# A recommendation tower on one core: compact loads and PSUM operands in the prologue, the last four steps in eight units of 128 rows, and a new order of the last unit

## The diff under test

The loads of the prologue are reordered: `ids` come first on SyncE's queue, the list for the one-hots goes over ScalarE's queue, and x follows behind the first two index lists. The dense context and its weights come as one 96 x 512 tile in place of 128 x 3072, are split into three bf16 parts there with two intermediate results in PSUM, go to DRAM once, and are laid out from there by 17 small loads. The first x transpose moves behind one-hot 8, the second to one-hot 42; the split's subtractions stand behind one-hots 28 and 33. Unit 0's transpose of e stands ahead of the last lookups, and its spreads wait for one kept bank each. Step 4 is split in two, so there are 12 units. In the last unit the spreads and contractions stand ahead of more of the older unit's layers. The second layer runs over the first half of h1 for both output halves, then over the second half.

```diff
-X1_AFTER = 12
+X0_AFTER, X1_AFTER = 8, 42
+DENSE_LEFT_AFTER, DENSE_LOW_AFTER = 28, 33
+FIRST_E_AFTER = NCH - 4
-WHOLE = 5
+WHOLE = 4
...
+        dense = prod[0:DROWS, dense_f:dense_f + DB]
+        dense_part = prod[0:DROWS, dense_f + DB:dense_f + DB + 3 * DB // 2].bitcast(BF16).rearrange("p (k n) -> p k n", k=3)
+        dense_whole, dense_rest = bank[5][0:DROWS, 0:DB], bank[6][0:DROWS, 0:DB]
...
@@ SyncE @@
-            sp.dma_start(idx_flat[:], T["small_ids"].rearrange("t (a n) -> (t a) n", a=96 // NDENSE)).then_inc(idx_in, 16)
             sp.dma_start(ids[:, 0:SUB], ids_rows[:, 0:SUB]).then_inc(ids_in[0], 16)
+            sp.dma_start(small[:], T["alpha_and_tables"]).then_inc(small_in, 16)
+            sp.dma_start(const[:], T["const"]).then_inc(const_in, 16)
+            sp.dma_start(ids[:, SUB:], ids_rows[:, SUB:]).then_inc(ids_in[1], 16)
+            sp.dma_start(vectors[:], T["vectors"]).then_inc(vectors_in, 16)
+            for n in range(2):
+                sp.wait_ge(idx_all[n], 16)
             load_x_nat(0)
...
+            for a in range(DENSE_BLOCKS + WEIGHT_BLOCKS):
+                sp.dma_start(dense[D * a:D * a + D], T["dense_and_weights"][0:D, DB * a:DB * a + DB]).then_inc(dense_in, 16)
             store_x_t(0)
             load_x_nat(2)
-            sp.dma_start(dense_w, T["dense_and_weights"]).then_inc(dense_in, 16)
             sp.wait_ge(x_t_out[0], 16 * X_GROUPS)
             for c in range(3):
                 load_x(c, 0)
+            sp.wait_ge(dense_low, 1)
+            sp.dma_start(dense_dram, dense_part).then_inc(dense_out, 16)
+            load_dense_parts()
...
@@ ScalarE @@
+            act.dma_start(idx_flat[:], T["small_ids"].rearrange("t (a n) -> (t a) n", a=96 // NDENSE)).then_inc(idx_in, 16)
+            act.wait_ge(idx_cast, 1)
+            act.dma_start(idx_dram.rearrange("t (a n) -> (t a) n", a=96 // NDENSE), idx_flat16[:]).then_inc(idx_out, 16)
...
-                nc.scalar.activation(dense_parts[:], dense_w, ACT.Copy).then_inc(dense_cast, 1)
+                nc.scalar.activation(dense_part[:, n], dense if n == 0 else dense_rest, ACT.Copy).then_inc(dense_cast, 1)
...
@@ VectorE @@
-            dve.wait_ge(zeroed, 3)
-            transpose_x(0)
...
-            def dense_less(n, out, done):
-                dve.wait_ge(dense_cast, n + 1)
-                for cols, factor in ((slice(0, B), pick[:, n:n + 1]), (slice(B, B + N1), pick[:, 2 + n:3 + n]), (slice(B + N1, DW), -1.0)):
-                    nc.vector.scalar_tensor_tensor(out=out[:, cols], in0=dense_parts[:, cols], scalar=factor, in1=dense_w[:, cols],
-                                                   op0=ALU.mult, op1=ALU.add).then_inc(done, 1)
+            def dense_less(n):
+                dve.wait_ge(dense_cast, n + 2)
+                if n == 0:
+                    nc.vector.tensor_tensor(dense_rest, dense_whole, dense_part[:, 0], ALU.subtract).then_inc(dense_left, 1)
+                else:
+                    nc.vector.tensor_tensor(dense_part[:, 2], dense_rest, dense_part[:, 1], ALU.subtract).then_inc(dense_low, 1)
...
@@ TensorE @@
             def spread_e(u, c):
-                if u > 0:
+                if u == 0:
+                    pe.wait_ge(oh_kept, 4 * (NPAIR - 1) + c + 1)
+                else:
                     pe.wait_ge(prod_ready, NPIECE * (u - 1) + min(2 * (c + 1), NPIECE))
...
             def second_layer(u):
-                for m in range(2):
-                    for c in range(N1 // P):
-                        if m == 0 and c % 2 == 0:
-                            emptied(f"a{c // 2}", u)
+                for half in range(2):
+                    emptied(f"a{half}", u)
+                    for m in range(2):
+                        for c in (2 * half, 2 * half + 1):
...
+                if n == FIRST_E_AFTER:
+                    pe.wait_ge(c_ready, 4)
+                    transpose_e(0)
...
             transpose_last(0)
+            first_layer(0, LAST - 1)
+            spread_e(LAST, 0)
+            first_layer(1, LAST - 1)
             transpose_last(1)
-            first_layer(0, LAST - 1)
-            first_layer(1, LAST - 1)
-            spread_e(LAST, 0)
             second_layer(LAST - 1)
             spread_e(LAST, 1)
             contract(0, LAST)
-            third_layer(LAST - 1)
             contract(1, LAST)
             transpose_last(2)
             contract(2, LAST)
             spread_e(LAST, 2)
             dense_layer(0, LAST)
             contract(3, LAST)
+            third_layer(LAST - 1)
             contract(4, LAST)
```

More of the change, by code:

```diff
@@ L65 @@
 LOW = slice(4 * D, 6 * D)
+LOW_2 = slice(4 * D, 5 * D)
+DB = 512
+DENSE_BLOCKS, WEIGHT_BLOCKS = B // DB, N1 // DB
+DROWS = (DENSE_BLOCKS + WEIGHT_BLOCKS) * D
 DW = B + 2 * N1
@@ L110, in uses_of @@
     if u == LAST:
-        return [("e0", u), ("e1", u)] + layers + [("e2", u), ("a0", u), ("a1", u)]
+        return [("e0", u), ("e1", u), ("b", u - 1), ("e2", u), ("a0", u), ("y", u - 1), ("a1", u)]
     return layers
@@ L125, in emptied_in @@
     if u == LAST:
-        return [("e0", u), ("e1", u), a0, a1, b, y, ("e2", u)]
+        return [("e0", u), a0, a1, ("e1", u), b, ("e2", u), y]
     return [a0, a1, b, y]
@@ L189, in interaction_tower @@
         al = prod[:, sel_a_f:sel_a_f + al_f].rearrange("p (k d r) -> p k d r", k=NPIECE, d=DD)
-        dense_w = prod[:, NPR * HALF_H * W - DW:]
+        dense_f = (NPR - 1) * HALF_H * W
+        dense = prod[0:DROWS, dense_f:dense_f + DB]
+        dense_part = prod[0:DROWS, dense_f + DB:dense_f + DB + 3 * DB // 2].bitcast(BF16).rearrange("p (k n) -> p k n", k=3)
         idx2 = [x[:].bitcast(F16).rearrange("p (t b) -> p t b", b=B) for x in (x0_odd, x1_odd, x2_odd)]
@@ L217, in interaction_tower @@
         gathered_last = [sem(f"gathered_last{c}") for c in range(3)]
-        dense_in, dense_cast, dense_left, dense_ready = sem("dense_in"), sem("dense_cast"), sem("dense_left"), sem("dense_ready")
+        dense_in, dense_cast, dense_left, dense_low = sem("dense_in"), sem("dense_cast"), sem("dense_left"), sem("dense_low")
+        dense_out, dense_ready = sem("dense_out"), sem("dense_ready")
         small_hi, small_left, small_mid, small_lo = (sem(n) for n in ("small_hi", "small_left", "small_mid", "small_lo"))
@@ L238, in interaction_tower @@
         idx_dram = nc.dram_tensor("idx16", [NDENSE, B], F16, kind="Internal").ap()
+        dense_dram = nc.dram_tensor("dense_by_part", [DROWS, 3, DB], BF16, kind="Internal").ap()
         x_dram = nc.dram_tensor("x_by_f", [STEPS, XT * P, W], F32, kind="Internal").ap()
@@ L264, in load_x @@
                 sp.dma_start(xp[c][s % 2][:], src.to_broadcast([rows, times, HALF_H * W])).then_inc(x_in[c][s % 2], 16)
-            sp.dma_start(idx_flat[:], T["small_ids"].rearrange("t (a n) -> (t a) n", a=96 // NDENSE)).then_inc(idx_in, 16)
-            sp.dma_start(ids[:, 0:SUB], ids_rows[:, 0:SUB]).then_inc(ids_in[0], 16)
-            load_x_nat(0)
-            sp.dma_start(const[:], T["const"]).then_inc(const_in, 16)
-            sp.dma_start(small[:], T["alpha_and_tables"]).then_inc(small_in, 16)
@@ L271, in _, with load_dense_parts @@
[L271 to L276, removed]
+            def load_dense_parts():
+                sp.wait_ge(dense_out, 16)
+                by_feature = dense_dram.rearrange("(a f) k n -> f k a n", f=D)
+                for n, (part, w_part) in enumerate(DENSE_PARTS):
+                    rows = dense_parts[D * n:D * n + D]
+                    sp.dma_start(rows[:, 0:B].rearrange("f (a n) -> f a n", n=DB), by_feature[:, part, 0:DENSE_BLOCKS]).then_inc(dense_ready, 16)
+                    sp.dma_start(rows[:, B:B + N1].rearrange("f (a n) -> f a n", n=DB), by_feature[:, w_part, DENSE_BLOCKS:]).then_inc(dense_ready, 16)
+                sp.dma_start(dense_parts[LOW_2, B + N1:].rearrange("f (a n) -> f a n", n=DB), by_feature[:, 2, DENSE_BLOCKS:]).then_inc(dense_ready, 16)
@@ L277, in _ @@
+            for n in range(2, NDENSE):
                 sp.dma_start(idx[n], idx_dram[n:n + 1, :].to_broadcast([P, B])).then_inc(idx_all[n], 16)
-                if n == 1:
-                    sp.dma_start(vectors[:], T["vectors"]).then_inc(vectors_in, 16)
             sp.dma_start(sel_a_flat, T["sel_a"]).then_inc(sel_a_in, 16)
             sp.dma_start(sel_o_sb[:], T["const_b"][:, B_SO:B_SO + NOT * P]).then_inc(sel_o_in, 16)
+            load_x_nat(1)
+            for a in range(DENSE_BLOCKS + WEIGHT_BLOCKS):
+                sp.dma_start(dense[D * a:D * a + D], T["dense_and_weights"][0:D, DB * a:DB * a + DB]).then_inc(dense_in, 16)
@@ L287, in _ @@
                 load_x(c, 0)
-            store_x_t(1)
-            load_x_nat(3)
-            sp.wait_ge(x_t_out[1], 16 * X_GROUPS)
+            sp.wait_ge(dense_low, 1)
+            sp.dma_start(dense_dram, dense_part).then_inc(dense_out, 16)
+            load_dense_parts()
             for c in range(3):
@@ L294, in _ @@
                 sp.wait_ge(oh_ready[last % NOH], last // NOH + 1)
```

(80 more changed lines are left out.)

## The computation

```python
e = stack([tbl_t[ids[:, t]] for t in range(16)], axis=1)          # 2048 x 16 x 16
A = repeat(r_x0, 16, axis=1)                                      # 2048 x 624 x 16
Bm = repeat(e, 39, axis=2).reshape(2048, 624, 16)
z = einsum('bnh,bnd,nk,khd,kd->bkh', A, Bm, alpha, w, hv[..., 0]) # 2048 x 16 x 16
h = concatenate([z.reshape(2048, 256), dense_ctx], axis=1)        # 2048 x 272
h = maximum(h @ W_top1 + b_top1, 0)                               # 512 wide
h = maximum(h @ W_top2 + b_top2, 0)                               # 256 wide
y = h @ W_top3                                                    # 2048 x 1
```

## Where the time went without the edit

| what | value |
|---|---|
| median of 3 runs | 231.86 us |
| the profiled execution: its time, its span | 229.84 us, 228.0 us |
| busy share of the span: PE, DVE, POOL, ACT | 86%, 67%, 69%, 25% |
| POOL: 160 gathers (L319), busy | 157.4 us, mean 984 ns, median 945 ns |
| first and last gather start | 3.3 us, 208.3 us |
| first and last one-hot (L479) start | 15.7 us, 58.0 us |
| first product of unit 0 (L502) starts | 64.84 us |
| z copied (L385), units 0 to 4 | 77.11, 95.65, 114.20, 132.74, 152.53 us |
| z copied (L385), units 5 to 10 | 166.72, 176.92, 187.10, 197.29, 207.61, 219.95 us |
| PE waits after 62 us: L601 for a product; L558 for gathers | 5.2 us; 1.0 us |

### Its profile

How to read it: one execution, slowest core, us unless ns; L and a number is a source line. 1 busy time by engine, 2 the same in 40 slices (tenths; PEclk the granted TensorE clock), 3 DMA queues, 4 the chain that set the end, 5 groups by cost and what they waited for, 6 DMA issues and landing times. The chain is left out here.

```text
span 228.0 us, 4605 instructions
## 1 busy us (share of the span) xinstructions
PE 196.0 (86%) x1940; PEld 138.1 (61%) x1940; DVE 151.8 (67%) x158; ACT 58.0 (25%) x145; POOL 157.6 (69%) x164
## 2 busy tenths in 40 slices
PE   0009799999676999899899979989999999998995
PEld 0006366595242586387377448648787979796873
DVE  3439999999969839819918933982718365472630
ACT  2210355055310132131041122213231323232322
POOL 3777777777877777777777777777777777775000
PEclk9999999999997999999999999999999999999999
DMA  5999999979590289998999969918954940000000
GB/s 156 242 318 404 241 416 388 218 191 324 144 262 7 52 182 325 365 225 295 331 198 398 240 142 352 220 16 218 346 125 170 322 83 10 9 9 9 0 3 0
DMA packets 36490, 45.38 MB, mean 199 GB/s; under 512 B 26635, under 2 KB 29942, under 8 KB 33142
## 3 DMA queue, kind: packets, MB, share of 16 engines
q1 hardware_dynamic: 31328, 43.76, 62.8%
q0 software_dynamic: 5120, 1.32, 5.3%
q10 hardware_dynamic: 22, 0.01, 0.0%
HBM read 39.80 MB, written 5.28 MB: 198 GB/s over the span
## 5 line engine op out<-in xcount | busy, mean ns | idle before, releaser
L319 POOL DMA_INDIRECT e_nat<-in_tbl_dram,ids x160 | 157.4, 984 | 51.3 <-issue 48.4
L502 DVE TENSOR_TENSOR prod<-x_odd,bank 128x1024 f32<-128x1024 f32 (+1 forms) x30 | 45.4, 1570 | 32.8 <-issue 26.1
L502 DVE TENSOR_TENSOR prod<-x_even,bank 128x2048 f32<-128x2048 f32 (+1 forms) x25 | 44.7, 1854 | 24.4 <-issue 21.9
L601 PE MATMUL bank<-prod,c_all 128*32 128x128 f32 (+1 forms) x880 | 47.3, 331 | 6.2 <-DVE prod L502 6.2
L529 PE MATMUL bank<-late,small_parts 125*64 125x512 bf16 x216 | 36.1, 402 | 18.2 <-DVE late L479 17.7
L529 PEld LDWEIGHTS bank<-late,small_parts 125*64 125x64 bf16 x216 | 20.0, 113 | 33.0 <-issue 18.0
L479 DVE TENSOR_SCALAR late<-x_odd,const 125x2048 bf16<-125x2048 f16 x54 | 36.3, 743 | 2.9 <-DMA x_odd<-idx 2.9
L601 PEld LDWEIGHTS bank<-prod,c_all 128*32 128x32 f32 x880 | 24.7, 110 | 20.4 <-DVE prod L502 10.9
L628 PE MATMUL bank<-z,late 128*128 128x128 f32 (+1 forms) x176 | 32.3, 328 | 0.0
L639 PE MATMUL bank<-h,late 128*128 128x128 f32 (+1 forms) x176 | 30.4, 325 | 0.1
L639 PEld LDWEIGHTS bank<-h,late 128*128 128x128 f32 x176 | 26.1, 191 | 2.7 <-ACT h L401 0.3
(11 more groups left out here) (46 smaller groups left out, 116.8 us busy)
## 6 DMA issues: line engine op xcount, KB each, us to landing
x_even<-x_by_f SPq DMA_DIRECT2D x12, 1024.0 KB, 12.2
x_odd<-x_by_f SPq DMA_DIRECT2D x12, 1024.0 KB, 9.7
x_by_f<-x_t SPq DMA_DIRECT2D x32, 160.0 KB, 4.6
x_nat<-in_r_x_dram SPq DMA_DIRECT2D x8, 624.0 KB, 5.3
x_odd<-idx SPq DMA_DIRECT2D x6, 512.0 KB, 7.4
e_nat<-in_tbl_dram,ids POOLq DMA_INDIRECT x160, 2.8
prod<-n_dense_and_weights_dram SPq DMA_DIRECT2D x1, 1536.0 KB, 8.3
prod<-in_sel_a_dram SPq DMA_DIRECT2D x1, 1280.0 KB, 11.8
```

Of the source, the lines that this page charges most:

```text
L319: nc.gpsimd.indirect_dma_start(e_nat[:, g, n * D:(n + 1) * D], None, T[f"tbl_{t}"], bass.IndirectOffsetOnAxis(ap=ids[:, g, t:t + 1], axis= ...
L502: nc.vector.tensor_tensor(piece[n % NPR][:, 0:HALF_H * wd].rearrange("p (h n) -> p h n", n=wd), x, e, ALU.mult).then_inc(prod_ready, 1)
L601: ins = nc.tensor.matmul(zp[32 * q:32 * q + 32, half * W:half * W + wd], c_all[:, k, pair, :], piece[n % NPR][:, pair * wd:(pair + 1) * wd ...
```

## Timing with the edit

Slower: a run takes 1.4% more time than it did.

The changed kernel takes 234.29 us (median of 6 runs, 233.32 to 235.71) against 231.31 us of the kernel before (6 runs, 229.88 to 232.30). The ratio is 1.0142 with a 95% interval of 1.0084 to 1.0200: it is slower, where 227.3 us had been forecast. The profiled execution took 233.99 us, with a span of 232.3 us.

A forecast was written before the change was run, and what follows sets the result against it. TensorE's units and GpSimd's gathers were taken to set the end together, so gathers 3.1 us earlier, plus about 1 us and 0.5 us saved behind them, summed to 4.6 us: 227.3 us, range 225.4 to 230.0.

The forecast's parts named there:

- TensorE and the gathers set the end together: Whole kernel: TensorE's units and GpSimd's 160 gathers run side by side; the end moves only with gathers plus work saved behind them.
- The gathers move by less: GpSimd's gathers: 3.1 us earlier, 2.7 us from two slow ones shortened and about 0.4 us from `ids` first in the queue.
- the long gathers: Two gathers of 1.96 and 2.63 us beside VectorE's wide dense subtractions, median 0.95; removing those was to return 2.7 us.
- TensorE's own net, 5 us: TensorE's stream: unit 0 about 7 us earlier, less 1.8 us for splitting step 4; more than the gathers can follow.
- the 7 us at unit 0: Unit 0 about 7 us earlier, as its transpose and spreads no longer wait for the whole prologue.
- The split of step 4: Step 4 as two units: claimed to give back 1.8 us, from 2 x 10.19 - 18.54.
- The tail: Behind the gathers: last unit's first spread waits less, about 1 us; final second layer has 8 matmuls left, saving 0.5 us.
- The way to be slower that was named: Long gathers stay, dense parts' DRAM round trip eats the prologue's gain, extra unit adds 1.8 us: 233.5 us; slower had chance 0.04.
- the prologue's gain: Kernel start: VectorE loses about 7 us of dense subtractions, first one-hot about 4 us sooner, unit 0 about 7 us earlier.

## Review

### Why the prediction was wrong

The cause of the slowdown is two losses that the reordered prologue brought, either of which holds the end by itself: one gather held up 10.13 us by VectorE's one-hots, and second-layer weights that land 6.0 us after TensorE wants them. With only the weights' loads moved ahead of the x loads the kernel took 233.91 us; with only VectorE's two dense subtractions taken out of the one-hots (their results left out) 233.77 us; with both 228.66 us, against 234.29 us of the change and about 231 us of the kernel before. Neither edit alone brings more than the spread of the runs, because TensorE's stream and GpSimd's gathers run side by side and the later one sets the end. A run in which both losses were only smaller, a gather held 7.35 us and a wait of 1.9 us for the weights, took 231.79 us.

- That TensorE and the gathers set the end together was right. It is why each loss hides behind the other: with the weights early, TensorE waited 8.7 us for gathers instead; with the gathers early, it waited 8.7 us for weights.
- "The gathers move by less": the forecast was 3.1 us earlier. This step failed. It took the long gathers to go with the wide subtractions, and with both losses removed they went (none over 1.25 us, last gather start 205.0 us against 208.25 before, so 3.3 us). It did not ask what the new, short subtraction does among the one-hots. A gather that runs beside the one-hots takes 1.02 us where 0.94 is usual, and ends about 0.15 us after the end of a one-hot, if the one-hots of a run are taken as evenly spaced: it seems to get through between two of them, which no run tested. Behind the subtraction one did not get through, and it was held until VectorE stopped running one-hots. With the x transpose at one-hot 36 in place of 42 the hold ended with the earlier transpose, after 6.15 us, and with no subtraction there was none. The last gather so started at 214.6 us, 6.4 us later than before. That GpSimd is kept waiting by VectorE's one-hots is what the Trainium skill has in the page "SBUF — State Buffer", section "Who interferes with whom": a `tensor_scalar` can run in a mode that takes a port pair shared with GpSimd, and a transfer issued by GpSimd is then starved of the port time for its descriptors. The traces agree with that in so far as a gather was held 10.13 us beside such instructions; the page tells of one instruction, and here the wait outlasted 14 of them.
- "TensorE's own net, 5 us": the 7 us at unit 0 were right (6.6 us measured), the net was not. The step that failed took units to follow at their old length and did not look at what stands in front of the weights on SyncE's queue: 17 small loads and a later x transpose put the second step's x loads at 60.29 us in place of 48.90, and the weights behind them. With the weights issued ahead of those x loads the wait was gone; that the 17 loads are what made the x loads late is read from the queue, and no run took them out. TensorE lost 7.6 us in unit 1: 6.0 us of waiting, and most of the rest because the granted clock was half at first when work came back. In the sum this alone made TensorE later than before.
- The split of step 4 was put at 1.8 us. To the middle of step 5 the change lost 0.6 us, since a wait of 1.0 us for gathers, which lengthened step 4 by 1.25 us in the kernel before, is gone.
- The tail was put at 1 us and 0.5 us; it gave 1.3 us in the last unit and 0.2 us behind it.
- The way to be slower that was named, at 233.5 us, came near the 234.29 us measured, but by luck. It had the old long gathers stay, and they went; it had the dense parts' way through DRAM eat the prologue's gain, and 6.6 us of it were there at unit 0. That way through DRAM was the right place, but the price lay with the transfers that queue behind it. Being slower at all got 4 chances in 100.

### What to carry to other kernels

When two streams take turns at the end, price a change on each by itself and look for what the change puts in front of every transfer on a queue, not only for what it takes off an engine; a repair of one stream that shows nothing may still be half of the answer. In these traces gathers issued by GpSimd beside a long run of one-hot compares on VectorE either passed, mostly in 1.02 us, or were held to about the end of the run, and a short operation put into the run changed which: look at the longest gather in the trace, not the median. An engine that is made earlier needs its next operands earlier too.

### What the runs showed that was not expected

- A gather can be held through a whole unbroken run of one-hots: 10.13, 7.35, 7.31, 6.15 and 4.63 us in five places, where 1.02 us is usual beside them. Four of the five ended within 0.2 us of the end of the run of one-hots; the 7.35 us one 0.8 us behind its last recorded one-hot. The 10.13 us one was not let in by the second small subtraction (0.68 us, one input in PSUM) in its middle. The Trainium skill says in the page "SBUF — State Buffer", section "Who interferes with whom", that such an instruction, with one input in SBUF and outside the two-port modes, does not contend with GpSimd; here it did not end the wait either. What decides which gather is held was not settled: in the kernel before, one that started 0.06 us ahead of its one-hot passed, where the 10.13 us one had started 0.07 us ahead; the 7.31 us one had started 0.5 us ahead of the one-hots.
- TensorE's idle time can cost twice: behind waits of 6.0 and 2.5 us the granted clock was at half for a while, which added about 1.6 us each time (7.6 us lost around the wait of 6.0 us, 4.1 us around that of 2.5 us). It need not: with the weights' loads moved ahead and the x transpose and both subtractions at one-hot 33, TensorE waited 2.85 us for gathers, the granted clock stayed at 1.00, and the unit grew by 3.1 us.
- A gather's landing is part of what TensorE waits for: after 2.4 us in the median with the DMA engines nearly idle (share 0.10), but 5.55 us with them full (1.04) in front of the wait of 2.5 us. With both losses away it was 7.7 us in front of the one wait for gathers left, and with only the weights' loads moved ahead 8.2 us in front of the longest, 6.1 us. What a held gather costs TensorE hangs on this too, and no run varied it.
